# The last batch of a graph-attention kernel finished in four groups of tiles instead of eight single tiles

## The chip, the cores and the metric

The kernel runs on one core of a Trainium2 chip. The metric is the device time of one execution in microseconds (us). A core has a matrix engine (PE, with PEld for its weight loads), a vector engine (DVE), an activation engine (ACT), a general engine (POOL) and a queue engine that issues the transfers (SP). Each runs its own instruction stream, and they wait for each other through semaphores.

## What is computed

The input is `x` of 8 batches x 1024 nodes x 128 features and an adjacency matrix of 1024 x 1024 for each batch. For each batch:

```python
h = maximum(layernorm(x), 0)
Wh = h @ W.T
e = leaky_relu(Wh @ a1 [:, None] + Wh @ a2 [None, :], 0.2)
attention = softmax(where(adj > 0, e, -9e15), axis=-1)
out = x + elu(attention @ Wh)
```

elu(y) is y for positive y, and exp(y) - 1 for negative y.

## The kernel before

The 1024 nodes of a batch are 8 tiles of 128 rows. A batch is worked in two halves of the program. The first half makes `Wh`, the score factors and, for each of the 8 source tiles `jt`, a row block of unnormalised attention weights (`edge_weights`, DVE, 128 x 1024). The second half is `product`: for a target tile `i` and a source tile `jt`, PE multiplies 128 x 128 weights by the 128 x 129 tile `v` (128 features and a column that sums the weights) and adds up the 8 source tiles in PSUM. The eight sums lie in three banks, `acc0` (tiles 0 to 2), `acc1` (3 to 5) and `acc2` (6 and 7). Each `product` is two instructions in the profile, since the data are float32.

Batches 0 to 6 are finished as a whole while PE works on the batch behind them: DVE copies the sums to `num` and takes the reciprocal `rden` of the sum of weights, POOL multiplies (`divide`), ACT takes relu(-y) and then exp(-relu(-y)), DVE combines to elu, POOL adds `x` (`residual`), and SP stores 512 KB.

Batch 7 (`LAST`) has nothing behind it, so it is finished in another way. PE streams source tiles 0 to 3 for all targets, and then `finish_last_tiles` takes source tiles 4 to 7 for one target tile after another, in the order `LAST_ORDER` = 0, 3, 6, 1, 4, 7, 2, 5. From the fourth target on it waits until an earlier one is copied out of the bank that it is about to write (`last_copied`). Behind each target there is a chain of seven instructions on four engines:

1. `average` on DVE: copy to `num` (L539), reciprocal (L541), y = num * rden (L543, TENSOR_SCALAR).
2. ACT: relu(-y) (L383) and exp of it (L385), in `last_e`, which is the buffer `hT`.
3. `finish` on DVE: max(exp - 1, y) (L549, SCALAR_TENSOR_TENSOR).
4. POOL: add `x` (L276) into `last`, which is the buffer `xn`.
5. SP: store 64 KB (L210).

DVE's order is written out by hand: `average` of target k, and then `finish` of target k - 1.

At the end of the program every engine loads a flag (`unsafe`, L150), and branches (L151) over a general path that these inputs do not need, to a common end (L45: a drain and a barrier of all engines). SP waits for the landing of all stores (L225) on its way there.

Of the kernel before, what the change touches and what calls it, by code (L numbers as in the profile page):

```python
# [9 lines left out]
ALU = mybir.AluOpType  # L10
ACT = mybir.ActivationFunctionType
# [3 lines left out]
def graph_attention_kernel(nc, x, adj, adj_turned, params, out):  # L15
# [24 lines left out]
    LAST_ORDER = (0, 3, 6, 1, 4, 7, 2, 5)  # L40
# [4 lines left out]
    with ctx:  # L45
# [65 lines left out]
        last_y, last_neg, last_ey = sem("last_y"), sem("last_neg"), sem("last_ey")  # L111
        last_elu, last_res = sem("last_elu"), sem("last_res")
        last_stored = sems("last_stored", TILES)
# [56 lines left out]
        def bank_of(i):  # L170
            return acc[i // 3][:, (i % 3) * NW:(i % 3 + 1) * NW]

        @block.sync
        def _(sp):
# [32 lines left out]
            for k, i in enumerate(LAST_ORDER):  # L207
                cols = slice(i * D, (i + 1) * D)
                sp.wait_ge(last_res, k + 1)
                sp.dma_start(out[LAST, :, i], last[:, cols]).then_inc(last_stored[i], 16)  # L210
# [13 lines left out]
            for i in range(TILES):  # L224
                sp.wait_ge(last_stored[i], 16)  # L225

        @block.gpsimd
        def _(pool):
# [44 lines left out]
            for k, i in enumerate(LAST_ORDER):  # L273
                cols = slice(i * D, (i + 1) * D)
                pool.wait_ge(last_elu, k + 1)
                nc.gpsimd.tensor_tensor(last[:, cols], last_e[:, cols], x_of(LAST, i, i + 1), ALU.add).then_inc(last_res, 1)  # L276
# [8 lines left out]
        def _(act):  # L285
# [94 lines left out]
            for k, i in enumerate(LAST_ORDER):  # L380
                cols = slice(i * D, (i + 1) * D)
                act.wait_ge(last_y, k + 1)
                nc.scalar.activation(last_e[:, cols], y[:, cols], ACT.Relu, scale=-1.0).then_inc(last_neg, 1)  # L383
                act.wait_ge(last_neg, k + 1)
                nc.scalar.activation(last_e[:, cols], last_e[:, cols], ACT.Exp, scale=-1.0).then_inc(last_ey, 1)  # L385
# [32 lines left out]
        def _(dve):  # L418
# [118 lines left out]
            def average(k, i):  # L537
                dve.wait_ge(last_summed, k + 1)
                nc.vector.tensor_tensor(num[:, i], bank_of(i), tiny_row[:, LAST % 2], ALU.add).then_inc(last_copied, 1)  # L539
                dve.wait_ge(last_copied, k + 1)  # L540
                nc.vector.reciprocal(rden[:, i:i + 1], num[:, i, D:NW]).then_inc(last_rden, 1)  # L541
                dve.wait_ge(last_rden, k + 1)
                nc.vector.tensor_scalar(y[:, i * D:(i + 1) * D], num[:, i, 0:D], rden[:, i:i + 1], None,  # L543
                                        ALU.mult).then_inc(last_y, 1)

            def finish(k, i):
                cols = slice(i * D, (i + 1) * D)
                dve.wait_ge(last_ey, k + 1)
                nc.vector.scalar_tensor_tensor(last_e[:, cols], last_e[:, cols], -1.0, y[:, cols],  # L549
                                               ALU.add, ALU.max).then_inc(last_elu, 1)  # L550
# [6 lines left out]
            for k, i in enumerate(LAST_ORDER):  # L557
                average(k, i)
                if k > 0:
                    finish(k - 1, LAST_ORDER[k - 1])  # L560
            finish(TILES - 1, LAST_ORDER[-1])

            def general_batch(n):
                dve.wait_ge(stored, 16 * LAST)
                for i in range(TILES):
                    dve.wait_ge(last_stored[i], 16)
# [40 lines left out]
        def _(pe):  # L607
# [37 lines left out]
            def product(n, i, jt):  # L645
                return nc.tensor.matmul(bank_of(i), weights[:, jt, i * P:(i + 1) * P], v[:, n % 2, jt],  # L646
                                        start=jt == 0 and i % 3 == 0, stop=jt == TILES - 1, skip_group_check=True)
# [127 lines left out]
```

## Time and profile before

| | us |
|---|---|
| median of 3 runs (lowest, highest) | 170.37 (170.01, 170.47) |
| the profiled execution's own time | 170.28 |
| its span, from the first to the last instruction | 168.5 |
| PE busy | 154.3 (92%) |
| DVE busy | 142.3 (84%) |
| ACT busy | 108.1 (64%) |
| POOL busy | 63.1 (37%) |

The granted TensorE clock is full for nearly all of the span (mean 0.988). The span is 1.8 us shorter than the execution's own time; what a change takes from the end of the span comes off both. Times in the rows below are counted from the start of the span. An engine's name with a q behind it (DVEq) is its instruction sequencer: loads of registers, branches and waits stand there.

### The profile page before, as it was taken

The page shows a single profiled execution, that of the slowest core. Times are in us where ns is not written, and L with a number is a line of the kernel's source. Part 1 is how long each engine was busy: PE and PEld are TensorE (multiplying, and loading weights), DVE is VectorE, ACT ScalarE, POOL GpSimd, SP SyncE. Part 2 cuts the span into 40 slices and gives each one's busy share as a digit, 9 for nine tenths or more (in the row PEclk, how much of TensorE's full clock was granted, in tenths as well). Part 3 has the DMA queues.
Part 4 walks back from the last instruction along what each step waited for, and adds up shares of the span by engine and source line. Part 5 has one row for each costly group of instructions (what it writes and reads, how often), then busy time and mean ns, then how long its engine had stood idle before and what let it go on. Part 6 is the DMA issues. An engine that isn't in the chain of part 4 may idle for free.

```text
span 168.5 us, 3361 instructions
## 1 busy us (share of the span) xinstructions
PE 154.3 (92%) x1329; PEld 152.0 (90%) x1329; DVE 142.3 (84%) x264; ACT 108.1 (64%) x161; POOL 63.1 (37%) x50
## 2 busy tenths in 40 slices
PE   5688996999999999999999999999999999999920
PEld 5677996999999999999999999999999999899920
DVE  1756499799998999899989999899989538999980
ACT  3066999955965698486875597459748877050560
POOL 2431330405345164608062524525453116143441
PEclk9999999999999999999999999999999999999995
DMA  5999999999972999099925996299503000300321
GB/s 156 372 427 424 426 416 417 417 418 421 417 319 99 356 428 375 12 309 422 428 89 187 383 424 259 109 350 420 247 0 124 4 0 2 124 4 0 140 82 41
DMA packets 8371, 42.33 MB, mean 251 GB/s; under 512 B 928, under 2 KB 2080, under 8 KB 4384
## 3 DMA queue, kind: packets, MB, share of 16 engines
q1 hardware_dynamic: 8352, 42.08, 62.5%
q8 instruction: 12, 0.20, 0.5%
q14 instruction: 7, 0.06, 0.1%
HBM read 37.88 MB, written 4.19 MB: 250 GB/s over the span
## 4 chain that ended last, share of the span: by engine, by line
PE 71%; DVE 16%; ACT 4%; DMA 2%; issue 2%; SPq 0%; POOLq 0%; POOL 0%
PE acc L646 53%; DVE weights L464 7%; PE prep L623 7%; PE g_row L641 4%; PE prep L612 4%; DMA w_all<-in_params 2%; DVE y L543 2%; PE acc L681 2%; ACT hT L288 1%; DVE xn L438 1%; DVE num L539 1%; ACT edges L327 1%; PE prep L627 1%; DVE hT L549 1%; DVE stats L422 1%
## 5 line engine op out<-in xcount | busy, mean ns | idle before, releaser
L646 PE MATMUL acc<-v,weights 128*128 128x129 f32 x1024 | 119.7, 275 | 0.9 <-DVE weights L464 0.5
L646 PEld LDWEIGHTS acc<-v,weights 128*128 128x128 f32 x1024 | 117.0, 192 | 1.7 <-DVE weights L464 0.7
L464 DVE SCALAR_TENSOR_TENSOR weights<-g_row,q_col,edges 128x1024 f32<-128x1024 f32 x64 | 79.4, 1275 | 7.3 <-PE g_row L641 5.0
L327 ACT ACTIVATE edges<-adj_cols 128x2048 bf16<-128x2048 int32 x31 | 58.8, 1906 | 25.5 <-DVE weights L464 25.5
L236 POOL TENSOR_TENSOR v<-wh,b_col 128x1032 f32<-128x1032 f32 (+2 forms) x9 | 15.4, 1720 | 36.9 <-ACT b_col L321 36.9
L231 POOL TENSOR_TENSOR rstd<-var,neg_half 128x8 f32<-128x8 f32 (+1 forms) x9 | 13.5, 1503 | 40.0 <-DVE var L427 40.0
L438 DVE TENSOR_SCALAR xn<-xs,stats,rstd 128x128 f32<-128x128 f32 x64 | 22.8, 418 | 2.1 <-POOL rstd L231 2.1
L248 POOL TENSOR_TENSOR res<-ey,xs 128x1024 f32<-128x1024 f32 x7 | 16.5, 2356 | 12.8 <-DVE ey L483 12.8
L623 PE MATMUL prep<-w_all,hT 128*128 128x130 f32 x128 | 15.9, 276 | 0.5 <-ACT hT L288 0.5
L623 PEld LDWEIGHTS prep<-w_all,hT 128*128 128x128 f32 x128 | 15.0, 191 | 1.1 <-ACT hT L288 0.7
L242 POOL TENSOR_TENSOR y<-num,rden 128x1024 f32<-128x1024 f32 x7 | 13.3, 1897 | 7.0 <-DVE rden L479 7.0
L422 DVE BATCH_NORM_STATS2 stats<-xs 128x6 f32<-128x256 f32 x32 | 11.3, 414 | 4.0 <-DMA xs<-in_x 4.0
L288 ACT ACTIVATE hT<-prep 128x512 f32<-128x512 f32 x16 | 9.3, 584 | 7.8 <-PE prep L612 7.8
L332 ACT ACTIVATE ey<-y 128x1024 f32<-128x1024 f32 x7 | 7.4, 1058 | 7.0 <-POOL y L242 7.0
L303 ACT ACTIVATE wh<-prep 128x390 f32<-128x390 f32 (+1 forms) x24 | 9.6, 453 | 1.1 <-PE prep L623 0.7
L473 DVE TENSOR_TENSOR num<-acc,tiny_row 128x387 f32<-128x387 f32 (+1 forms) x21 | 10.1, 509 | 0.0
L612 PE MATMUL prep<-ident,xn 128*128 128x128 f32 x64 | 9.2, 291 | 0.0
L483 DVE SCALAR_TENSOR_TENSOR ey<-ey,y 128x1024 f32<-128x1024 f32 x7 | 8.5, 1214 | 0.0
L641 PE MATMUL g_row<-ident,g_col 128*128 128x128 f32 x64 | 8.4, 274 | 0.0
L612 PEld LDWEIGHTS prep<-ident,xn 128*128 128x128 f32 x64 | 8.1, 153 | 0.0
L334 ACT ACTIVATE ey<-ey 128x1024 f32<-128x1024 f32 x7 | 7.4, 1058 | 0.2
L641 PEld LDWEIGHTS g_row<-ident,g_col 128*128 128x128 f32 x64 | 7.1, 137 | 0.1
(46 smaller groups left out, 67.8 us busy)
## 6 DMA issues: line engine op xcount, KB each, us to landing
adj_cols<-in_adj_turned SPq DMA_DIRECT2D x31, 1024.0 KB, 12.6
xs<-in_x SPq DMA_DIRECT2D x7, 512.0 KB, 5.7
out<-res SPq DMA_DIRECT2D x7, 512.0 KB, 3.0
adj_cols<-in_adj_turned SPq DMA_DIRECT2D x2, 512.0 KB, 6.0
xs<-in_x SPq DMA_DIRECT2D x2, 256.0 KB, 2.9
out<-xn SPq DMA_DIRECT2D x8, 64.0 KB, 1.6
w_all<-in_params SPq DMA_DIRECT2D x1, 129.0 KB, 4.1
```

What stands on the lines that cost most here:

```text
L231: nc.gpsimd.tensor_tensor(rstd[:, t0:t1], var[:, t0:t1], neg_half[:, t0:t1], ALU.pow).then_inc(rstd_ready, 1)
L236: nc.gpsimd.tensor_tensor(v[:, n % 2, t0:t1], wh[:, n % 2, t0:t1, 2:2 + NW], b_col[:, t0:t1].unsqueeze(2).to_broadcast([P, t1 - t0, NW]), ...
L242: nc.gpsimd.tensor_tensor(tiles(y[:, :]), num[:, :, 0:D], spread(rden[:, :], TILES), ALU.mult).then_inc(y_ready, 1)
L248: nc.gpsimd.tensor_tensor(res[:, :], ey[:, :], xs[:, n], ALU.add).then_inc(res_ready, 1)
L327: nc.scalar.activation(edges[:, 2 * c:2 * c + 2], adj_cols[:, slot], ACT.Relu, scale=LARGE).then_inc(edges_ready, 1)
L422: last = nc.vector.bn_stats(stats[:, par, 2 * q:2 * q + 2].rearrange("p r s -> p (r s)"), pair)
L438: done = nc.vector.tensor_scalar(xn[:, t * D:(t + 1) * D], x_of(n, t, t + 1), stats[:, n % 2, t, 1:2], rstd[:, t:t + 1], ALU.subtract, ALU ...
L464: nc.vector.scalar_tensor_tensor(weights[:, jt], g_row[:, :], q_col[:, n % 2, jt:jt + 1], edges[:, jt], ALU.max, ALU.min).then_inc(weighte ...
L612: last = nc.tensor.transpose(prep[half][:, t * P:(t + 1) * P], xn[:, (half * HT + t) * D:(half * HT + t + 1) * D], ident[:, :])
L623: last = nc.tensor.matmul(bank[:, (t - t0) * UW:(t - t0 + 1) * UW], hT[:, t * P:(t + 1) * P], u[:, :], start=True, stop=True)
L641: last = nc.tensor.transpose(g_row[:, t * P:(t + 1) * P], g_col[:, t:t + 1].to_broadcast([P, P]), ident[:, :])
L646: return nc.tensor.matmul(bank_of(i), weights[:, jt, i * P:(i + 1) * P], v[:, n % 2, jt], start=jt == 0 and i % 3 == 0, stop=jt == TILES - ...
```

## The change

The targets are finished in four groups, tiles 0 to 2, 3 to 5, 6, and 7. Tile 7 gets a bank of its own (`prep1`), so a group is all that its bank holds, and PE no longer waits for a copy. out = elu(y) + x is computed as (exp(min(y, 0)) - 1) + (max(y, 0) + x). DVE copies and takes the reciprocals of a whole group and makes min(y, 0) in one instruction. ACT makes max(y, 0), tile by tile, for groups 0, 2 and 3, and DVE adds `x` to it; POOL makes max(y, 0) and adds `x` for group 1. ACT takes the exponential, and DVE puts both parts together, as the last arithmetic before the store.

```diff
@@ -37,7 +37,7 @@
     LAST = BATCHES - 1
     STREAMED = TILES - 2
     LAST_STREAMED = HT
-    LAST_ORDER = (0, 3, 6, 1, 4, 7, 2, 5)
+    LAST_GROUPS = ((0, 3), (3, 6), (6, 7), (7, 8))
 
     adj_t = adj.rearrange("b (t p) j -> b p t j", p=P)
...
@@ -167,7 +168,9 @@
         def spread(ap, n):
             return ap.unsqueeze(2).to_broadcast([P, n, D])
 
-        def bank_of(i):
+        def bank_of(i, n):
+            if n == LAST and i == TILES - 1:
+                return prep[1][:, 0:NW]
             return acc[i // 3][:, (i % 3) * NW:(i % 3 + 1) * NW]
 
         @block.sync
...
@@ -204,10 +207,9 @@
                         load_adj(n + 2, c)
                 if n > 0:
                     store(n - 1)
-            for k, i in enumerate(LAST_ORDER):
-                cols = slice(i * D, (i + 1) * D)
-                sp.wait_ge(last_res, k + 1)
-                sp.dma_start(out[LAST, :, i], last[:, cols]).then_inc(last_stored[i], 16)
+            for k, (t0, t1) in enumerate(LAST_GROUPS):
+                sp.wait_ge(last_out, k + 1)
+                sp.dma_start(out[LAST, :, t0:t1], tiles(last[:, t0 * D:t1 * D])).then_inc(last_stored[k], 16)
 
             def general_tile(n, r, t):
                 sp.dma_start(gen_adj, adj_t[bass.ds(n, 1), :, t:t + 1, :].rearrange("o p t j -> p (o t j)")
...
@@ -270,10 +272,15 @@
                     scale_rows(n + 1)
                 if n > 0:
                     residual(n - 1)
-            for k, i in enumerate(LAST_ORDER):
-                cols = slice(i * D, (i + 1) * D)
-                pool.wait_ge(last_elu, k + 1)
-                nc.gpsimd.tensor_tensor(last[:, cols], last_e[:, cols], x_of(LAST, i, i + 1), ALU.add).then_inc(last_res, 1)
+            t0, t1 = LAST_GROUPS[1]
+            cols = slice(t0 * D, t1 * D)
+            pool.wait_ge(last_rden, 2)
+            for i in range(t0, t1):
+                done = nc.gpsimd.tensor_scalar(y[:, i * D:(i + 1) * D], num[:, i, 0:D], rden[:, i:i + 1], 0.0,
+                                               ALU.mult, ALU.max)
+            done.then_inc(last_product, 1)
+            pool.wait_ge(last_product, 1)
+            nc.gpsimd.tensor_tensor(y[:, cols], y[:, cols], x_of(LAST, t0, t1), ALU.add).then_inc(last_z_pool, 1)
 
             def general_batch(n):
                 pool.wait_ge(gen_var, n + 1)
...
@@ -377,12 +384,16 @@
                     exp_shifted(n + 1)
                     mark_edges(n + 1, 2)
                     mark_edges(n + 1, 3)
-            for k, i in enumerate(LAST_ORDER):
-                cols = slice(i * D, (i + 1) * D)
-                act.wait_ge(last_y, k + 1)
-                nc.scalar.activation(last_e[:, cols], y[:, cols], ACT.Relu, scale=-1.0).then_inc(last_neg, 1)
-                act.wait_ge(last_neg, k + 1)
-                nc.scalar.activation(last_e[:, cols], last_e[:, cols], ACT.Exp, scale=-1.0).then_inc(last_ey, 1)
+            for k, (t0, t1) in enumerate(LAST_GROUPS):
+                cols = slice(t0 * D, t1 * D)
+                if k != 1:
+                    act.wait_ge(last_rden, k + 1)
+                    for i in range(t0, t1):
+                        done = nc.scalar.activation(y[:, i * D:(i + 1) * D], num[:, i, 0:D], ACT.Relu,
+                                                    scale=rden[:, i:i + 1])
+                    done.then_inc(last_pos, 1)
+                act.wait_ge(last_min, k + 1)
+                nc.scalar.activation(last_e[:, cols], last_e[:, cols], ACT.Exp).then_inc(last_exp, 1)
 
             def general_batch(n):
                 for half in range(2):
...
@@ -534,36 +545,57 @@
                 if n > 0:
                     elu(n - 1)
 
-            def average(k, i):
+            def average(k):
+                t0, t1 = LAST_GROUPS[k]
+                cols = slice(t0 * D, t1 * D)
+                src = bank_of(t0, LAST)
+                if t1 - t0 > 1:
+                    src = acc[t0 // 3][:, 0:(t1 - t0) * NW]
                 dve.wait_ge(last_summed, k + 1)
-                nc.vector.tensor_tensor(num[:, i], bank_of(i), tiny_row[:, LAST % 2], ALU.add).then_inc(last_copied, 1)
+                nc.vector.tensor_tensor(num[:, t0:t1], src.rearrange("p (t c) -> p t c", c=NW),
+                                        tiny_row[:, LAST % 2:LAST % 2 + 1, :].to_broadcast([P, t1 - t0, NW]),
+                                        ALU.add).then_inc(last_copied, 1)
                 dve.wait_ge(last_copied, k + 1)
-                nc.vector.reciprocal(rden[:, i:i + 1], num[:, i, D:NW]).then_inc(last_rden, 1)
+                nc.vector.reciprocal(rden[:, t0:t1], num[:, t0:t1, D]).then_inc(last_rden, 1)
                 dve.wait_ge(last_rden, k + 1)
-                nc.vector.tensor_scalar(y[:, i * D:(i + 1) * D], num[:, i, 0:D], rden[:, i:i + 1], None,
-                                        ALU.mult).then_inc(last_y, 1)
-
-            def finish(k, i):
-                cols = slice(i * D, (i + 1) * D)
-                dve.wait_ge(last_ey, k + 1)
-                nc.vector.scalar_tensor_tensor(last_e[:, cols], last_e[:, cols], -1.0, y[:, cols],
-                                               ALU.add, ALU.max).then_inc(last_elu, 1)
+                nc.vector.scalar_tensor_tensor(tiles(last_e[:, cols]), num[:, t0:t1, 0:D], 0.0,
+                                               spread(rden[:, t0:t1], t1 - t0), ALU.min, ALU.mult).then_inc(last_min, 1)
+
+            def add_row(k, count):
+                t0, t1 = LAST_GROUPS[k]
+                cols = slice(t0 * D, t1 * D)
+                dve.wait_ge(last_pos, count)
+                nc.vector.tensor_tensor(y[:, cols], y[:, cols], x_of(LAST, t0, t1), ALU.add).then_inc(last_z, 1)
+
+            def add_exponential(k, semaphore, count):
+                t0, t1 = LAST_GROUPS[k]
+                cols = slice(t0 * D, t1 * D)
+                dve.wait_ge(last_exp, k + 1)
+                dve.wait_ge(semaphore, count)
+                nc.vector.scalar_tensor_tensor(last[:, cols], last_e[:, cols], -1.0, y[:, cols],
+                                               ALU.add, ALU.add).then_inc(last_out, 1)
 
             dve.wait_ge(smax_filled, 1)
             nc.vector.tensor_reduce(smax_all[:, :], prep[0][:, 0:P], AX.X, ALU.max).then_inc(smax_known, 1)
             dve.wait_ge(smax_known, 1)
             nc.vector.tensor_scalar(unsafe[:, :], smax_all[:, :], SAFE_SCORE, None, ALU.is_gt).then_inc(unsafe_ready, 1)
             dve.wait_ge(y_ready, LAST)
-            for k, i in enumerate(LAST_ORDER):
-                average(k, i)
-                if k > 0:
-                    finish(k - 1, LAST_ORDER[k - 1])
-            finish(TILES - 1, LAST_ORDER[-1])
+            average(0)
+            add_row(0, 1)
+            add_exponential(0, last_z, 1)
+            average(1)
+            average(2)
+            average(3)
+            add_exponential(1, last_z_pool, 1)
+            add_row(2, 2)
+            add_exponential(2, last_z, 2)
+            add_row(3, 3)
+            add_exponential(3, last_z, 3)
 
             def general_batch(n):
                 dve.wait_ge(stored, 16 * LAST)
-                for i in range(TILES):
-                    dve.wait_ge(last_stored[i], 16)
+                for k in range(len(LAST_GROUPS)):
+                    dve.wait_ge(last_stored[k], 16)
                 pair_statistics(n, 0, 0, PAIRS).then_inc(gen_stats, 1)
                 dve.wait_ge(gen_stats, n + 1)
                 nc.vector.tensor_scalar(var[:, :], stats[:, 0, :, 2], D * EPS, None, ALU.add).then_inc(gen_var, 1)
...
@@ -643,8 +675,9 @@
                 last.then_inc(g_filled, 1)
 
             def product(n, i, jt):
-                return nc.tensor.matmul(bank_of(i), weights[:, jt, i * P:(i + 1) * P], v[:, n % 2, jt],
-                                        start=jt == 0 and i % 3 == 0, stop=jt == TILES - 1, skip_group_check=True)
+                alone = n == LAST and i == TILES - 1
+                return nc.tensor.matmul(bank_of(i, n), weights[:, jt, i * P:(i + 1) * P], v[:, n % 2, jt],
+                                        start=jt == 0 and (i % 3 == 0 or alone), stop=jt == TILES - 1, skip_group_check=True)
 
             def sum_source(n, jt):
                 pe.wait_ge(weighted, TILES * n + jt + 1)
...
@@ -668,12 +701,12 @@
                             last.then_inc(num_summed, 1)
 
             def finish_last_tiles():
-                for k, i in enumerate(LAST_ORDER):
-                    wait(pe, last_copied, k - len(BANKS) + 1)
-                    for jt in range(LAST_STREAMED, TILES):
-                        if k == 0:
-                            pe.wait_ge(weighted, TILES * LAST + jt + 1)
-                        last = product(LAST, i, jt)
+                for k, (t0, t1) in enumerate(LAST_GROUPS):
+                    for i in range(t0, t1):
+                        for jt in range(LAST_STREAMED, TILES):
+                            if i == 0:
+                                pe.wait_ge(weighted, TILES * LAST + jt + 1)
+                            last = product(LAST, i, jt)
                     last.then_inc(last_summed, 1)
 
             def warm(count):
```

PE's order in the last batch, before. The rows are those from source tiles 4 to 7 on; `acc0` to `acc2` are the banks.

```order
365 L646 MATMUL acc0<-v,weights 128x129 [waits weighted] x4
366 L646 MATMUL acc1<-v,weights 128x129 x4
367 L646 MATMUL acc2<-v,weights 128x129 x4
368 L646 MATMUL acc0<-v,weights 128x129 [waits last_copied]
369 L646 MATMUL acc0<-v,weights 128x129 x3
370 L646 MATMUL acc1<-v,weights 128x129 [waits last_copied]
371 L646 MATMUL acc1<-v,weights 128x129 x3
```

The same place now:

```order
368 L679 MATMUL acc0<-v,weights 128x129 [waits weighted] x4
369 L679 MATMUL acc0<-v,weights 128x129 x8
370 L679 MATMUL acc1<-v,weights 128x129 x12
371 L679 MATMUL acc2<-v,weights 128x129 x4
372 L679 MATMUL prep1<-v,weights 128x129 x4
```

The bank changes three times instead of seven, and the waits for `last_copied` are gone.

DVE's order for the first three targets of the last batch, before (`hT` is `last_e`):

```order
179 L539 TENSOR_TENSOR num<-acc0,tiny_row 128x129 [waits last_summed,y_ready]
180 L541 RECIPROCAL rden<-num 128x1 [waits last_copied]
181 L543 TENSOR_SCALAR y<-num,rden 128x128 [waits last_rden]
182 L539 TENSOR_TENSOR num<-acc1,tiny_row 128x129 [waits last_summed]
183 L541 RECIPROCAL rden<-num 128x1 [waits last_copied]
184 L543 TENSOR_SCALAR y<-num,rden 128x128 [waits last_rden]
185 L549 SCALAR_TENSOR_TENSOR hT<-hT,y 128x128 [waits last_ey]
```

The end of DVE's order now, from the copy of group 1 on (L555 copy, L559 reciprocal, L561 min(y, 0), L568 `add_row`, L575 `add_exponential`). First the three `average`:

```order
184 L555 TENSOR_TENSOR num<-acc1,tiny_row 128x387 [waits last_summed]
185 L559 RECIPROCAL rden<-num 128x3 [waits last_copied]
186 L561 SCALAR_TENSOR_TENSOR hT<-num,rden 128x384 [waits last_rden]
187 L555 TENSOR_TENSOR num<-acc2,tiny_row 128x129 [waits last_summed]
188 L559 RECIPROCAL rden<-num 128x1 [waits last_copied]
189 L561 SCALAR_TENSOR_TENSOR hT<-num,rden 128x128 [waits last_rden]
190 L555 TENSOR_TENSOR num<-prep1,tiny_row 128x129 [waits last_summed]
191 L559 RECIPROCAL rden<-num 128x1 [waits last_copied]
192 L561 SCALAR_TENSOR_TENSOR hT<-num,rden 128x128 [waits last_rden]
```

and behind them, down to the flag, the five that end the batch:

```order
193 L575 SCALAR_TENSOR_TENSOR xn<-hT,y 128x384 [waits last_z_pool,last_exp]
194 L568 TENSOR_TENSOR y<-y,xs 128x128 [waits last_pos]
195 L575 SCALAR_TENSOR_TENSOR xn<-hT,y 128x128 [waits last_z,last_exp]
196 L568 TENSOR_TENSOR y<-y,xs 128x128 [waits last_pos]
197 L575 SCALAR_TENSOR_TENSOR xn<-hT,y 128x128 [waits last_z,last_exp]
198 L151 TENSOR_LOAD unsafe [waits unsafe_ready]
```

All three groups' `average` now stand ahead of the wait for POOL (`last_z_pool`), and DVE, not POOL, has the last arithmetic instruction. The line numbers of the changed kernel are those of its own file; the flag and the branch are L151 and L152 there.

## Rows read from the trace of the kernel before

**Rows 1.** Timeline of PE and PEld: start us, duration us, then the instructions, merged.
```profile
141.90 3.74 PE L646 MATMUL acc<-v,weights 128*128 128x129 f32 x32
...
146.83 14.36 PE L646 MATMUL acc<-v,weights 128*128 128x129 f32 x122 [0.42 <-DVE num L473]
...
157.17 3.83 PEld L646 LDWEIGHTS acc<-v,weights 128*128 128x128 f32 x32 [0.22 <-DVE num L539]
```

**Rows 2.** Timeline of POOL and DVE where the last batch's first target begins.
```profile
154.47 2.35 POOL L248 TENSOR_TENSOR res<-ey,xs 128x1024 f32<-128x1024 f32 x1 [5.15 <-DVE ey L483]
...
154.71 0.29 DVE L539 TENSOR_TENSOR num<-acc,tiny_row 128x129 f32<-128x129 f32 x1
155.04 0.16 DVE L541 RECIPROCAL rden<-num 128x1 f32<-128x1 f32 x1
155.24 1.68 DVE L543 TENSOR_SCALAR y<-num,rden 128x128 f32<-128x128 f32 x1
156.83 0.28 DVE L539 TENSOR_TENSOR num<-acc,tiny_row 128x129 f32<-128x129 f32 x1
```

**Rows 3.** Timeline of the last two targets, to the last arithmetic.
```profile
162.46 0.29 DVE L539 TENSOR_TENSOR num<-acc,tiny_row 128x129 f32<-128x129 f32 x1
...
162.98 0.29 DVE L543 TENSOR_SCALAR y<-num,rden 128x128 f32<-128x128 f32 x1
163.18 0.28 DVE L549 SCALAR_TENSOR_TENSOR hT<-hT,y 128x128 f32<-128x128 f32 x1
...
163.98 0.29 DVE L549 SCALAR_TENSOR_TENSOR hT<-hT,y 128x128 f32<-128x128 f32 x1 [0.52 <-ACT hT L385]
164.35 0.45 POOL L276 TENSOR_TENSOR xn<-hT,xs 128x128 f32<-128x128 f32 x1 [0.36 <-DVE hT L549]
```

**Rows 4.** The branch over the general path (L151): duration ns min/median/max, start us.
```profile
L151 PEldq COMPARE_BRANCH  x1: 3554/3554/3554, 160.9 to 160.9; - x1
L151 ACTq COMPARE_BRANCH  x1: 45/45/45, 164.4 to 164.4; - x1
L151 DVEq COMPARE_BRANCH  x1: 72/72/72, 164.9 to 164.9; - x1
```

**Rows 5.** The common end (L45), same columns.
```profile
L45 ACTq DRAIN  x1: 8/8/8, 164.6 to 164.6; - x1
...
L45 SPq DRAIN  x1: 7/7/7, 167.9 to 167.9; - x1
L45 DVEq DRAIN  x1: 63/63/63, 168.2 to 168.2; - x1
```

**Rows 6.** Time from issue to landing of the last batch's eight stores (L210).
```profile
DMA to landing us min/median/max: 1.6/1.6/2.9
```

**Rows 7.** Durations of single instructions over the whole span, ns min/median/max.
```profile
L483 DVE SCALAR_TENSOR_TENSOR ey<-ey,y x7: 1211/1214/1216, 49.4 to 153.2; 128x1024 f32<-128x1024 f32 x7
...
L473 DVE TENSOR_TENSOR num<-acc,tiny_row x21: 414/550/561, 35.6 to 146.7; 128x387 f32<-128x387 f32 x14, 128x258 f32<-128x258 f32 x7
...
L248 POOL TENSOR_TENSOR res<-ey,xs x7: 2348/2357/2362, 50.7 to 154.5; 128x1024 f32<-128x1024 f32 x7
...
L236 POOL TENSOR_TENSOR v<-wh,b_col x9: 617/1912/1916, 16.3 to 138.4; 128x1032 f32<-128x1032 f32 x7, 128x258 f32<-128x258 f32 x1, 128x774 f32<-128x774 f32 x1
...
L293 ACT ACTIVATE hsum_wide<-ones,hsum x8: 492/494/500, 12.6 to 129.6; 128x128 f32<-128x128 f32 x8
...
L385 ACT ACTIVATE hT<-hT x8: 309/310/310, 157.3 to 163.6; 128x128 f32<-128x128 f32 x8
```

**Rows 8.** Timeline: a batch's layer norm on DVE beside POOL, and its second half later.
```profile
59.74 1.90 POOL L242 TENSOR_TENSOR y<-num,rden 128x1024 f32<-128x1024 f32 x1
...
60.35 2.15 DVE L438 TENSOR_SCALAR xn<-xs,stats,rstd 128x128 f32<-128x128 f32 x4
...
63.76 1.10 DVE L438 TENSOR_SCALAR xn<-xs,stats,rstd 128x128 f32<-128x128 f32 x4
```

**Rows 9.** The costliest lines of POOL: busy us and mean ns of one.
```profile
L231 POOL TENSOR_TENSOR rstd<-var,neg_half 128x8 f32<-128x8 f32 (+1 forms) x9 | 13.5, 1503 | 40.0 <-DVE var L427 40.0
```

More of the change, by code:

```diff
@@ L110, in graph_attention_kernel @@
         last_summed, last_copied, last_rden = sem("last_summed"), sem("last_copied"), sem("last_rden")
-        last_y, last_neg, last_ey = sem("last_y"), sem("last_neg"), sem("last_ey")
-        last_elu, last_res = sem("last_elu"), sem("last_res")
-        last_stored = sems("last_stored", TILES)
+        last_min, last_exp, last_pos = sem("last_min"), sem("last_exp"), sem("last_pos")
+        last_product, last_z, last_z_pool = sem("last_product"), sem("last_z"), sem("last_z_pool")
+        last_out = sem("last_out")
+        last_stored = sems("last_stored", len(LAST_GROUPS))
         smax_found = sem("smax_found")
@@ L223, in _ @@
             sp.wait_ge(stored, 16 * LAST)
-            for i in range(TILES):
-                sp.wait_ge(last_stored[i], 16)
+            for k in range(len(LAST_GROUPS)):
+                sp.wait_ge(last_stored[k], 16)
         @block.gpsimd
@@ L556, in _ @@
             dve.wait_ge(y_ready, LAST)
-            for k, i in enumerate(LAST_ORDER):
-                average(k, i)
-                if k > 0:
-                    finish(k - 1, LAST_ORDER[k - 1])
-            finish(TILES - 1, LAST_ORDER[-1])
+            average(0)
[9 more added lines that the diff above has]
+            add_exponential(3, last_z, 3)
             def general_batch(n):
                 dve.wait_ge(stored, 16 * LAST)
-                for i in range(TILES):
-                    dve.wait_ge(last_stored[i], 16)
+                for k in range(len(LAST_GROUPS)):
+                    dve.wait_ge(last_stored[k], 16)
                 pair_statistics(n, 0, 0, PAIRS).then_inc(gen_stats, 1)
```

## The prediction

> **What bounds the kernel now.** I read the timeline of PE first. In the last batch PE runs without a real gap from 146.83 to 161.19 us [rows 1], so up to there PE is the bound, and the change takes no matmul away. What it can win is a small wait of PE, and the tail behind PE: from 161.19 to the span's end at 168.5 are 7.3 us.
>
> PE's own pace: 32 instructions in 3.74 us without a wait [rows 1], the last of them 0.28 long, so one each 0.112 us, and 0.9 us for a target's eight. At that pace the 122 instructions from 146.83 on would end at 146.83 + 121 x 0.112 + 0.28 = 160.6. PE ended 0.5 later, because the targets' copies came late: 0.22 of it stands in the weight loads' row. DVE began the first target at 154.71, but its TENSOR_SCALAR (L543) took 1.68 us where later ones take 0.29 [rows 2, 3]. It ended at 156.92, 0.10 after POOL's `residual` (154.47 + 2.35 = 156.82). From the second target's copy at 156.83 to the eighth's at 162.46 DVE takes 0.94 us a target, no less than PE's pace, so it never makes the loss good: the last copy starts 1.3 after PE's end [rows 1 to 3].
>
> Then the last chain: copy, reciprocal, product, two on ACT, L549 to 164.27, POOL's addition to 164.80 [rows 3].
>
> What ends the span is not the obvious store. Each engine branches over the general path and drains. ACT's branch is at 164.4 and its drain at 164.6; DVE's branch is at 164.9 and its drain only at 168.2; PE's branch took 3.55 us [rows 4, 5]. So on DVE the way past the general path costs 3.3 us in which nothing is computed. SP, behind the last landing, drains at 167.9, and DVE 0.3 later, so DVE's is the last [rows 5]. DVE's exit starts at the end of its own last instruction, 164.27: from there to 168.49 are 4.2 us. SP's starts at POOL's end, 164.80, and takes 3.1 us to its drain. **The span's end now is DVE's last instruction plus 4.2.** POOL's last addition is not on it.
>
> **The change part by part.** The work moves on to DVE, so I lay out DVE's instructions in their new order. Costs:
> - One that needs the one before starts 0.04 after its end (154.71 + 0.29 to 155.04 [rows 2]); one that doesn't starts 0.09 before it (162.98 + 0.29 to 163.18 [rows 3]).
> - DVE, 384 columns: 128 take 0.285 and 1024 take 1.214 [rows 3, 7], so 0.55; the copy of 387 is 0.56 at most [rows 7]. The reciprocal stays near 0.17 [rows 2].
> - ACT, 128 columns scaled by a vector: 0.31 without a vector, 0.49 with two [rows 7], so 0.40 with one; three in a row 0.4 x 3 - 0.18 = 1.0.
> - POOL, sum of two full tiles: 0.45 for 128 and 2.357 for 1024 [rows 3, 7], 1.00 for 384.
> - POOL's TENSOR_SCALAR stands nowhere in the trace. The nearest is a product with a value per row: 258 columns 0.617 and 1032 columns 1.912 [rows 7], thus 0.185 + 1.67 ns a column, 0.40 for 128. From below it is the 0.185 alone; from above 1.5, POOL's dearest small instruction [rows 9]. I take 0.40, since that row multiplies one tile by one value per row, as the new one does, and the 1.5 is a power.
>
> Group 0. PE's waits are gone. 40 instructions stand behind group 0, so it is summed at 160.6 - 4.5 = 156.15; with 0.1 for the release and rounding, DVE copies from 156.3 to 156.86, has the reciprocals at 157.07, and makes min(y, 0) from 157.10. ACT's three end at 158.1, DVE adds x to 158.7 and combines to 159.27. L543's stall of 1.4 us goes for good: its instruction is gone, and POOL is free from 156.82. But it buys little: DVE now waits for a group of three in its place, and then for ACT.
>
> Group 1 was summed at 158.9, so DVE is the late one again. Copy 159.18 to 159.74, reciprocals to 159.95, min(y, 0) 159.98 to 160.53. POOL could begin at 160.02, 0.07 after the reciprocals.
>
> Here comes the question that decides. L543 reads `num` and `rden` and was held until POOL ended [rows 2]; four layer norm instructions took 2.15 us beside POOL and 1.10 later [rows 8]. The copy that reads a bank was not held beside the same POOL instruction (0.29 [rows 2]). Never does a DVE instruction with two full tiles from SBUF run beside POOL in this trace. The new min(y, 0) is such a one, with L543's own operands, so I take it as held and holding. By the Trainium skill (SBUF — State Buffer, Who interferes with whom) a DVE instruction with two SBUF inputs and an instruction of GpSimd (POOL) that reads SBUF exclude each other for their whole length, whoever comes first. By that rule the sum is the one that follows here; without it, it is the first rival's.
>
> Held: POOL's first product gets through after 160.53 and ends with its 0.21 for the columns at 160.74, the second at 161.10. DVE in the meantime copied tile 6 (160.44 to 160.73, reciprocal to 160.93); its min waits from 160.97 for 161.10 and ends 0.13 later, and POOL's third product ends at 161.45. POOL's addition runs 161.50 to 162.50. DVE copies tile 7 (161.15 to 161.44, reciprocal to 161.64), and its min waits from 161.68 for 162.50 and ends at 162.63. PE (160.6) and ACT are long done.
>
> Then DVE alone: combine group 1 from 162.54, add and combine tile 6, add and combine tile 7. In starts and ends from there: 0.46, 0.75; 0.79, 1.07; 0.98, 1.27; 1.31, 1.59. DVE ends at 164.13, against 164.27 before: 0.14 earlier.
>
> The stores: the last is issued at DVE's end instead of POOL's, 0.7 earlier, lands 1.6 to 2.9 later [rows 6], and hides behind DVE's exit of 4.2; without that cover it would need 3.1. Four stores instead of eight, and group 1's 192 KB, lie ahead of it and are hidden too. PE's earlier end (0.5) is worth nothing, since DVE comes to groups 1 to 3 late. The second set of waits on DVE's combine costs at most some hundredths. Sum: 170.28 - 0.14 = 170.14 for the profiled execution; the median of the runs is 0.09 above that execution, too little to act on. Forecast: 170.1, no change that counts.
>
> **The rivals.**
> 1. *DVE and POOL don't hold each other.* For it: the reciprocal, SBUF alone, ran beside POOL in 0.16 [rows 2]; against it: L543. POOL's three products end at 160.02 + 1.12 = 161.14, its addition at 162.19, DVE combines from 162.21 and ends at 163.80: 0.47 less, 169.8. If POOL's products cost the 0.185 alone, DVE's own order is the limit (161.88), and it is 169.5. By the Trainium skill (GPSIMD Engine Reference, When to use GPSIMD) one-input work on GpSimd (POOL) goes at roughly line rate; that would put a product between the two, near 0.3 us, and this rival near 169.5.
> 2. *DVE's exit gets short.* DVE has fewer instructions, so the branch and its target lie elsewhere in its code; ACT's branch costs 0.2, and if DVE's does too, SP's 3.1 sets the end: 164.13 + 3.1 + 0.3 = 167.5, 1.0 less, 169.3 (168.0 if the store lands in 1.6). Against it: the general path that DVE jumps over is about as long as before.
> 3. *POOL's product is dear: slower.* Group 1's combine waits for POOL, and four instructions behind it, the exit too. Each 0.1 more for a product is 0.3 at the end. At twice my price, 0.8, it is 171.3; it gets slower than can be mistaken from 0.62 a product on; at 1.5 it would be 173.4. Against it: no plain product in the trace costs so much.
>
> **How the numbers follow.** What a measurement can tell here is 0.3%, 0.5 us. Chances: forecast (held) 0.42; rival 1 0.30, half of it beyond 0.5 us; rival 2 0.08; rival 3 0.12; something else, either way, 0.08. Faster: 0.03 + 0.17 + 0.07 + 0.04 = 0.31, and I say 0.33; slower 0.03 + 0.10 + 0.03 = 0.16; the same 0.51. The forecast's own range is 169.8 to 170.5 (a product of 0.3 to 0.5). The range of 169.2 to 171.0 takes in rival 1 and half of rivals 2 and 3.
>
> **What would show it.** PE without a gap to 160.6 and group copies from 156.3 and 159.2: the first steps. POOL's first product starting near 160.0 and lasting longer than the next, and the min of tile 7 lasting some 0.9 us: held; all three products alike and that min at 0.29: rival 1. POOL's product in its own row: its price. DVE's drain 3.3 after its branch: the exit. Wrong I'd be above all if POOL's product isn't near 0.40, if the two don't hold each other, or if DVE's end doesn't carry the span's.

## The result: 0.5% slower, and the profile after

The changed kernel takes 171.14 us (median of 20 runs) against 170.31 for the kernel before (20 runs); the ratio is 1.0052, with a 95% interval of 1.0035 to 1.0070. The forecast was 170.1 and no change that counts, with 169.2 to 171.0 as the wider range; 171.14 lies outside both. The profiled execution took 171.06, its span is 169.3. One kernel among the experiments below, the one with the later min(y, 0), was profiled in a slow execution (2.7 us over its median), so only durations and holds are read from that profile and four of its cells in the table are empty.

The first view is the timeline of the last batch in the changed kernel: start us, duration us, engine, line. L555 is DVE's copy, L559 its reciprocal, L561 min(y, 0), L568 the addition of x, L575 the combination; L392 and L396 are ACT's max and exponential; L279 and L283 are POOL's product and addition.

```profile
156.12 0.56 DVE L555 TENSOR_TENSOR num<-acc,tiny_row 128x387 f32<-128x387 f32 x1 [1.57 <-PE acc L679]
...
156.93 0.98 ACT L392 ACTIVATE y<-num,rden 128x128 f32<-128x128 f32 x3 [5.67 <-DVE rden L559]
...
158.60 0.56 DVE L575 SCALAR_TENSOR_TENSOR xn<-hT,y 128x384 f32<-128x384 f32 x1
159.08 0.56 DVE L555 TENSOR_TENSOR num<-acc,tiny_row 128x387 f32<-128x387 f32 x1
...
159.42 1.06 PE L679 MATMUL prep<-v,weights 128*128 128x129 f32 x8
159.67 0.18 DVE L559 RECIPROCAL rden<-num 128x3 f32<-128x3 f32 x1
159.88 0.56 DVE L561 SCALAR_TENSOR_TENSOR hT<-num,rden 128x384 f32<-128x384 f32 x1
159.95 2.52 POOL L279 TENSOR_SCALAR y<-num,rden 128x128 f32<-128x128 f32 x3 [3.35 <-DVE rden L559]
...
160.87 0.29 DVE L561 SCALAR_TENSOR_TENSOR hT<-num,rden 128x128 f32<-128x128 f32 x1
...
161.60 0.29 DVE L561 SCALAR_TENSOR_TENSOR hT<-num,rden 128x128 f32<-128x128 f32 x1
...
162.55 0.99 POOL L283 TENSOR_TENSOR y<-y,xs 128x384 f32<-128x384 f32 x1
163.64 0.56 DVE L575 SCALAR_TENSOR_TENSOR xn<-hT,y 128x384 f32<-128x384 f32 x1 [1.75 <-POOL y L283]
164.12 0.28 DVE L568 TENSOR_TENSOR y<-y,xs 128x128 f32<-128x128 f32 x1
164.51 0.29 DVE L575 SCALAR_TENSOR_TENSOR xn<-hT,y 128x128 f32<-128x128 f32 x1
164.72 0.29 DVE L568 TENSOR_TENSOR y<-y,xs 128x128 f32<-128x128 f32 x1
165.11 0.29 DVE L575 SCALAR_TENSOR_TENSOR xn<-hT,y 128x128 f32<-128x128 f32 x1
```

Read it from the end. DVE ends at 165.40, where it ended at 164.27 before [rows 3]. Ahead of its last five instructions it waited 1.75 us, and the name behind the arrow is POOL's addition. That could not start before POOL's three products, which took 2.52 us together. In the summary of the products' line (ns min/median/max) one, at 1077, stands out from two of about 740; it is the first:

```profile
L279 POOL TENSOR_SCALAR y<-num,rden x3: 737/743/1077, 159.9 to 161.7; 128x128 f32<-128x128 f32 x3
```

The exit answers to [rows 4, 5]. First the branch, then the common end:

```profile
L152 DVEq COMPARE_BRANCH  x1: 72/72/72, 166.0 to 166.0; - x1
```

```profile
L45 SPq DRAIN  x1: 7/7/7, 167.5 to 167.5; - x1
L45 DVEq DRAIN  x1: 62/62/62, 169.0 to 169.0; - x1
```

SP is through with the stores at 167.5, 0.4 earlier than before, and DVE drains 1.5 us behind it. The stores have 1.5 us of room here; DVE's late end is what the span carries.

### The profile page after: what moved, and what is told of

It is laid out like the page before. It is cut to its first block, busy times and chain, and to the rows that moved or that the text cites. A ratio compares the mean times of both kernels' runs of the same rounds, so it can differ in the third digit from the quotient of the medians.

```text
span 169.3 us, 3335 instructions
## 1 busy us (share of the span) xinstructions
PE 153.5 (91%) x1329; PEld 151.7 (90%) x1329; DVE 140.3 (83%) x251; ACT 106.2 (63%) x154; POOL 63.1 (37%) x46
## 4 chain that ended last, share of the span: by engine, by line
PE 76%; DVE 9%; ACT 5%; DMA 2%; issue 2%; POOL 2%; SPq 0%; POOLq 0%; DVEq 0%
PE acc L679 58%; PE prep L655 7%; DVE weights L475 4%; PE g_row L673 4%; PE prep L644 4%; DMA w_all<-in_params 2%; PE acc L714 2%; POOL y L279 1%; ACT hT L295 1%; DVE xn L449 1%; ACT edges L334 1%; DVE xn L575 1%; PE prep L659 1%; DVE stats L433 1%; DVE num L555 1%
## 5 line engine op out<-in xcount | busy, mean ns | idle before, releaser
L679 PE MATMUL acc<-v,weights 128*128 128x129 f32 x1008 | 118.1, 275 | 0.9 <-DVE weights L475 0.5
L679 PEld LDWEIGHTS acc<-v,weights 128*128 128x128 f32 x1008 | 115.4, 192 | 1.4 <-DVE weights L475 0.7
```

The source lines that it names most:

```text
L679: return nc.tensor.matmul(bank_of(i, n), weights[:, jt, i * P:(i + 1) * P], v[:, n % 2, jt], start=jt == 0 and (i % 3 == 0 or alone), stop ...
```

## The experiments

All but two, which ran once, were timed in turn with the kernel before, in sessions in which that kernel's own median was 170.15 to 170.35; so the ratios compare them better than the medians do. One measure serves for most of them: how long after PE's last matmul DVE's last arithmetic instruction ends ("between" in the table). It leaves out the few tenths by which executions differ ahead of the last batch. (In the kernel before PE itself is held up 0.5 us, so 3.1 there stands for 3.6.)

| kernel | median us | ratio to before (95%) | PE's end | DVE's end | between | span | outside the span |
|---|---|---|---|---|---|---|---|
| before | 170.15 to 170.35 | | 161.19 | 164.28 | 3.1 | 168.5 | 1.8 |
| changed | 171.14 | 1.0052 (1.0035 to 1.0070) | 160.48 | 165.40 | 4.9 | 169.3 | 1.8 |
| ACT makes all max(y, 0) | 169.88 | 0.9988 (0.9967 to 1.0008) | 160.98 | 164.38 | 3.4 | 168.7 | 1.9 |
| and no POOL | 170.28 | 1.0019 (0.9992 to 1.0045) | 160.47 | 164.22 | 3.7 | 168.0 | 2.3 |
| min(y, 0) later | 171.00 | 1.0037 (1.0009 to 1.0065) | | | | | 1.8 |
| before, no exit | 169.13 | 0.9916 (0.9887 to 0.9945) | 160.76 | 163.84 | 3.1 | 166.6 | 2.2 |
| changed, no exit | 169.18 | 0.9931 (0.9902 to 0.9960) | 160.22 | 165.14 | 4.9 | 167.2 | 2.0 |
| before, early elu | 168.94 | 0.9918 (0.9888 to 0.9948) | 160.67 | 162.70 | 2.0 | 166.7 | 1.8 |
| groups, no min | 169.82 | 0.9984 (0.9965 to 1.0004) | 161.20 | 164.46 | 3.3 | 168.5 | 2.3 |
| singles, no POOL | 168.55 | 0.9918 (0.9892 to 0.9943) | 160.46 | 162.21 | 1.8 | 166.2 | 2.3 |

The last column is the median, over all executions, of the time less the span. In the three kernels where POOL has no instruction in the last batch it is 2.2 to 2.4 in each of their 30 executions, where the kernel before has 1.7 to 1.9. So it isn't true of these three that what is taken from the end of the span comes off the time as a whole: they give 0.45 us of it back. Why was not tried.

**Take the products from POOL.** In the changed kernel, ACT makes max(y, 0) for group 1 too, and POOL only adds x:

```diff
-                if k != 1:
-                    act.wait_ge(last_rden, k + 1)
-                    for i in range(t0, t1):
+                act.wait_ge(last_rden, k + 1)
+                for i in range(t0, t1):
...
-            pool.wait_ge(last_rden, 2)
-            for i in range(t0, t1):
-                done = nc.gpsimd.tensor_scalar(y[:, i * D:(i + 1) * D], num[:, i, 0:D], rden[:, i:i + 1], 0.0,
-                                               ALU.mult, ALU.max)
-            done.then_inc(last_product, 1)
-            pool.wait_ge(last_product, 1)
+            pool.wait_ge(last_pos, 2)
...
```

(The cut part makes DVE's counts for tiles 6 and 7 follow.)

> ACT makes max(y, 0) for group 1 as well, and POOL only adds x. Theory A (POOL's three products, 2.5 us where 1.1 was forecast, are the whole loss): ACT's three end at 160.85, POOL's addition at 161.9, DVE combines group 1 at 161.9 instead of 163.64 and ends 1.7 us earlier than in the changed kernel: near 169.4, 0.5% under the kernel before. Rival B (finishing three tiles at once is itself the loss, POOL only a part): DVE ends less than 0.8 earlier and the time stays at or over the kernel before's 170.3.

Measured 169.88 and 0.9988: the loss is gone, but the 0.5% gain that I expected is not there. DVE ends 1.5 us closer to PE (3.4 for 4.9), where I expected 1.7. What is missing there stands in the timeline of POOL and DVE:

```profile
161.44 1.07 POOL L278 TENSOR_TENSOR y<-y,xs 128x384 f32<-128x384 f32 x1 [4.35 <-ACT y L386]
...
162.10 0.56 DVE L555 SCALAR_TENSOR_TENSOR hT<-num,rden 128x128 f32<-128x128 f32 x1
162.62 0.56 DVE L569 SCALAR_TENSOR_TENSOR xn<-hT,y 128x384 f32<-128x384 f32 x1
```

DVE's last min(y, 0) takes 0.56 instead of 0.29: it ends at 162.66, 0.15 behind POOL's addition (162.51). POOL's sum of two tiles held it. The larger part of what is missing comes behind DVE's end: the exit took 4.3 in this execution, not the 3.9 of the changed kernel.

**Take POOL out.** As above, and DVE adds x to group 1:

```diff
-            add_exponential(1, last_z_pool, 1)
+            add_row(1, 2)
+            add_exponential(1, last_z, 2)
...
```

> As the first, but DVE adds x to group 1 too; POOL does nothing in the last batch. Theory A: DVE's own order is the limit, its addition runs 161.8 to 162.4, it ends near 164.2, 1.2 us earlier than in the changed kernel: near 169.9. Rival B: no faster than the kernel before, 170.3 or over.

Measured 170.28, 1.0019: not to be told from the kernel before, 0.4 over what theory A gave. DVE's end is where it was expected (164.22), 1.2 less than in the changed kernel, and the span ends as early as that makes it (168.0); the 0.4 is the time outside the span. So without POOL's products nothing of the loss stands out from the intervals, and Theory A holds for that; but what is left of the groups is no gain. There DVE is the limit: it never waits from group 1's copy on. Its last six, none with a wait in front:

```profile
161.80 0.55 DVE L560 TENSOR_TENSOR y<-y,xs 128x384 f32<-128x384 f32 x1
162.46 0.56 DVE L567 SCALAR_TENSOR_TENSOR xn<-hT,y 128x384 f32<-128x384 f32 x1
162.93 0.29 DVE L560 TENSOR_TENSOR y<-y,xs 128x128 f32<-128x128 f32 x1
163.32 0.29 DVE L567 SCALAR_TENSOR_TENSOR xn<-hT,y 128x128 f32<-128x128 f32 x1
163.53 0.29 DVE L560 TENSOR_TENSOR y<-y,xs 128x128 f32<-128x128 f32 x1
163.92 0.29 DVE L567 SCALAR_TENSOR_TENSOR xn<-hT,y 128x128 f32<-128x128 f32 x1
```

**POOL's product by itself.** Three more of them, behind batch 6's `divide`; their output is not used:

```diff
+                if n == LAST:
+                    for i in range(3):
+                        nc.gpsimd.tensor_scalar(probe[:, i], x_of(LAST, i, i + 1), neg_half[:, i:i + 1], 0.0,
+                                                ALU.mult, ALU.max)
```

> Three more products of POOL of the same form (128x128, one value per row, multiply and max with 0) run near 149 us, when POOL is idle and DVE runs only instructions with one full SBUF input. Their result is not used. Price: 0.72 each if that is POOL's own price for it, 0.40 if the last batch's surroundings made it dear. The 0.34 that the first of the last batch takes more than the other two: if DVE's min(y, 0) held it, it stays at 1.08 in the last batch and the three here are alike; if it is a cost of the first use of this instruction, the first here has it and the last batch's first takes 0.74. Time like the changed kernel's.

The lines of the extra products and of the last batch's (ns min/median/max):

```profile
L274 POOL TENSOR_SCALAR probe<-xs,neg_half x3: 716/716/720, 148.9 to 150.3; 128x128 f32<-128x128 f32 x3
...
L284 POOL TENSOR_SCALAR y<-num,rden x3: 742/743/1075, 159.8 to 161.6; 128x128 f32<-128x128 f32 x3
```

0.72 is POOL's own price, the first use costs nothing more, and in the last batch the first is still at 1.08. The time (170.94, one run) is that of the changed kernel.

**DVE's min(y, 0) of group 1 behind tile 6's reciprocal.** `average` now ends before its last instruction, which becomes `minimum` (group 0's follows its `average` at once):

```diff
             average(1)
             average(2)
+            minimum(1)
+            minimum(2)
             average(3)
+            minimum(3)
...
```

> DVE makes group 1's min(y, 0) behind tile 6's copy and reciprocal, so that POOL's first product starts beside instructions with at most one full SBUF input. Held by min(y, 0): the first product takes 0.74 instead of 1.08, POOL and DVE end 0.3 us earlier, near 170.8; the min may then be held itself behind a product and take up to 1.2. A cost of the first use or of POOL's start: 1.08 and the time stay.

The first product is at 0.72 now, so it was DVE's 384-column min that had held it for 0.35:

```profile
L279 POOL TENSOR_SCALAR y<-num,rden x3: 722/818/825, 162.7 to 164.2; 128x128 f32<-128x128 f32 x3
```

The other way round there was no hold. This is DVE's timeline, where group 1's min starts inside POOL's first product (162.71 to 163.43) and tile 6's as that product ends, the first 0.58 long and the second 0.32:

```profile
162.91 0.82 DVE L565 SCALAR_TENSOR_TENSOR hT<-num,rden 128x384 f32<-128x384 f32 x2
```

The later products pay 0.1 each instead, so POOL's three take 2.32 for 2.52. In time that is 1.0037 for 1.0052, which the intervals don't tell apart.

**The exit taken away,** in the kernel before and in the changed one. The branch and the general path are left out on all engines:

```diff
         def general_path(eng, batch, tile, end=None):
+            return
```

> The kernel before without the branch and the general path behind it on all engines; the reference's result for these inputs needs neither. Theory (the span ends with DVE's exit, 4.2 us behind its last instruction): that exit falls away and SP's last landing sets the end, which without the engines' late loading of instructions comes near 166.5; the span ends near 167.2 to 167.6, 0.9 to 1.3 us earlier, time near 169.2. Rival (the stores set the end and DVE's late drain only stands beside them): under 0.5 us less.

> The changed kernel in the same way. Theory: its last store is issued at 165.43 and lands at 167.0; without DVE's exit of 3.9 the span ends near 167.5 instead of 169.3, time near 169.3. So the changed kernel loses about its whole disadvantage against the kernel before without the exit, since it is DVE's late end that the exit carries to the span's end. Rival: as above, under 0.5 us less, and the changed kernel stays 0.8 over its partner.

Measured 0.9916 and 0.9931: 1.2 to 1.4 us off the kernel before, 2.0 off the changed one. Both end in the same place, 169.13 and 169.18, as expected, though DVE's end is as late as ever in the changed kernel (4.9 behind PE). The drains of the changed kernel without the exit, and its stores:

```profile
L45 DVEq DRAIN  x1: 303/303/303, 164.9 to 164.9; - x1
L45 SPq DRAIN  x1: 7/7/7, 167.0 to 167.0; - x1
L213 SPq DMA_DIRECT2D out<-xn x4: 332/332/333, 158.9 to 165.2; - x4
```

SP's is 0.5 earlier than with the exit (167.5), DVE's 4.1 (169.0), and the span is 2.1 shorter. The same in the kernel before:

```profile
L45 SPq DRAIN  x1: 7/7/7, 166.3 to 166.3; - x1
L211 SPq DMA_DIRECT2D out<-xn x8: 332/332/333, 158.1 to 164.4; - x8
```

The kernel before alone would not show it, since there the last landing comes earlier as well: SP's drain moved from 167.9 to 166.3. Nor is DVE's late end free without the exit. It reaches the end through the last store, issued at 165.2 for 164.4, and in the two profiled executions 0.6 of it is left in the span; in the medians the difference is inside the intervals.

**The kernel before with L543 as another instruction.**

```diff
-                nc.vector.tensor_scalar(y[:, i * D:(i + 1) * D], num[:, i, 0:D], rden[:, i:i + 1], None,
-                                        ALU.mult).then_inc(last_y, 1)
+                nc.vector.scalar_tensor_tensor(y[:, i * D:(i + 1) * D], num[:, i, 0:D], 1.0,
+                                               rden[:, i:i + 1].to_broadcast([P, D]),
+                                               ALU.mult, ALU.mult).then_inc(last_y, 1)
```

> The kernel before with L543 as SCALAR_TENSOR_TENSOR, with rden spread over the columns: one-element-a-cycle, two SBUF inputs, 0.29 either way. If POOL's sum of two tiles holds back a DVE instruction with two SBUF inputs (in the run where POOL only adds x, one took 0.56 instead of 0.29), the first one takes 1.6 as before and nothing changes. If it holds back only the fast mode of TENSOR_SCALAR, it takes 0.29, DVE is no longer 1.3 us late, and the span ends 1.0 to 1.3 earlier.

Timeline of POOL and DVE:

```profile
154.17 2.36 POOL L248 TENSOR_TENSOR res<-ey,xs 128x1024 f32<-128x1024 f32 x1 [5.15 <-DVE ey L483]
...
154.93 1.74 DVE L543 SCALAR_TENSOR_TENSOR y<-num,rden 128x128 f32<-128x128 f32 x1
```

It is held, to 156.67, 0.14 behind POOL's end. Nothing changed (170.12, one run): the stall of [rows 2] is no matter of TENSOR_SCALAR, and a SCALAR_TENSOR_TENSOR with the same two inputs from SBUF waits just so.

**The kernel before with that stall moved away.** Batch 6's elu stands ahead of batch 7's last edge weights, so POOL's `residual` runs earlier:

```diff
                 edge_weights(n, 6)
+                if n == LAST:
+                    elu(n - 1)
                 edge_weights(n, 7)
...
-                if n > 0:
+                if 0 < n < LAST:
                     elu(n - 1)
```

> The kernel before with batch 6's elu on DVE moved ahead of batch 7's last edge weights, so that POOL's residual of batch 6 runs near 153.3 to 155.7 and not 154.5 to 156.8. Theory (the 1.4 us for which DVE's L543 is held behind POOL are what makes DVE late all through the last batch in the kernel before, and DVE's end carries the span's): L543's first takes 0.5 instead of 1.68, DVE ends 0.9 to 1.0 earlier, time near 169.3, under both kernels. Rival (PE sets the pace and the end's lateness comes from the chain of the last tile): the same time within 0.3.

Measured 0.9918, 168.94. Timeline of POOL and DVE at the first two targets:

```profile
152.76 2.36 POOL L248 TENSOR_TENSOR res<-ey,xs 128x1024 f32<-128x1024 f32 x1 [3.96 <-DVE ey L483]
...
155.05 0.29 DVE L545 TENSOR_SCALAR y<-num,rden 128x128 f32<-128x128 f32 x1
...
155.35 0.29 DVE L541 TENSOR_TENSOR num<-acc,tiny_row 128x129 f32<-128x129 f32 x1
```

POOL is not quite done (155.12) when L545 starts, and it takes 0.29 all the same. The second target's copy starts at 155.35, not 156.83 [rows 2]. DVE ends 2.0 behind PE instead of 3.1. The price, a wait of PE of 0.2 us for the edge weights, is small:

```profile
153.93 6.74 PE L648 MATMUL acc<-v,weights 128*128 128x129 f32 x58 [0.21 <-DVE weights L464]
```

**Groups without min(y, 0).** The groups as in the run without POOL. ACT takes exp(y) straight from the sums, without the min; an exponential over 1 is cut off by DVE in the combination, and the -1 moves into the addition of x:

```diff
+                for i in range(t0, t1):
+                    done = nc.scalar.activation(last_e[:, i * D:(i + 1) * D], num[:, i, 0:D], ACT.Exp,
+                                                scale=rden[:, i:i + 1])
+                done.then_inc(last_exp, 1)
...
-                nc.vector.scalar_tensor_tensor(last[:, cols], last_e[:, cols], -1.0, y[:, cols],
-                                               ALU.add, ALU.add).then_inc(last_out, 1)
+                nc.vector.scalar_tensor_tensor(last[:, cols], last_e[:, cols], 1.0, y[:, cols],
+                                               ALU.min, ALU.add).then_inc(last_out, 1)
...
```

> The changed kernel's four groups without POOL and without DVE's min(y, 0): ACT makes max(y, 0) and exp(y) straight from the sums for all groups, DVE adds (max(y, 0) - 1) + x and then min(exp(y), 1). DVE has two instructions less of 0.55 and two of 0.29. Theory (DVE's instructions behind PE's end are the rest of the loss once POOL is out): DVE ends near 163.3 instead of 165.4, now behind ACT, time near 169.3, under the kernel before. Rival (groups of three can't do better than the kernel before): 170.0 to 170.5, as in the two runs that took work from POOL.

A miss: 0.9984, not under the kernel before by more than its interval, and DVE ends 3.3 behind PE where 2.8 was expected. ACT's and DVE's timeline at group 1:

```profile
160.81 0.98 ACT L384 ACTIVATE y<-num,rden 128x128 f32<-128x128 f32 x3 [1.31 <-DVE rden L553]
...
161.70 0.97 ACT L388 ACTIVATE hT<-num,rden 128x128 f32<-128x128 f32 x3
161.83 0.56 DVE L559 SCALAR_TENSOR_TENSOR y<-y,xs 128x384 f32<-128x384 f32 x1
...
162.71 0.56 DVE L566 SCALAR_TENSOR_TENSOR xn<-hT,y 128x384 f32<-128x384 f32 x1 [0.32 <-ACT hT L388]
```

What DVE no longer does, ACT does tile by tile, in 1.9 us for a group of three, and DVE waits for it with all of group 1 still to be combined. The 0.45 outside the span comes on top.

**Singles without POOL.** The early elu, single tiles in the old order, and the new formula in the form of the run before; per tile ACT makes two, DVE copy, the previous tile's (max(y, 0) - 1) + x, reciprocal, and the previous tile's combination:

```diff
-                average(k, i)
+                copy_last(k, i)
                 if k > 0:
+                    add_row(k - 1, LAST_ORDER[k - 1])
+                invert(k, i)
+                if k > 0:
                     finish(k - 1, LAST_ORDER[k - 1])
...
```

> Single tiles in the order of the kernel before, batch 6's elu early as in the run before, and the last batch in the new formula without POOL: DVE copy, reciprocal, (max(y, 0) - 1) + x, and min(exp(y), 1) + that; ACT makes max(y, 0) and exp(y) from the sums. Behind PE's end one tile is left: copy, reciprocal, ACT's two, DVE's two, 1.6 us. Theory: DVE ends near 162.4 where the kernel before has 164.3; with DVE's exit of 4.2 the span ends near 166.6 and the time is 168.4 to 168.8, at or under the run with the early elu alone. Rival: DVE's four instructions a tile (0.9 us) and ACT's exit or the stores set the end, no gain over the early elu alone (168.9).

Measured 168.55, 0.9918. The last tile on ACT and DVE (PE ended at 160.46):

```profile
160.49 0.29 DVE L536 TENSOR_TENSOR num<-acc,tiny_row 128x129 f32<-128x129 f32 x1
...
161.09 0.40 ACT L379 ACTIVATE y<-num,rden 128x128 f32<-128x128 f32 x1 [0.20 <-DVE rden L540]
161.40 0.39 ACT L380 ACTIVATE hT<-num,rden 128x128 f32<-128x128 f32 x1
161.52 0.29 DVE L545 SCALAR_TENSOR_TENSOR y<-y,xs 128x128 f32<-128x128 f32 x1
161.92 0.29 DVE L552 SCALAR_TENSOR_TENSOR xn<-hT,y 128x128 f32<-128x128 f32 x1
```

DVE's end (162.21) and the span (166.2) are 0.2 and 0.4 under what was expected. Against the early elu alone the profile shows 0.3 us less between PE and DVE and 0.5 less span, but 0.45 comes back outside the span and the ratios are the same, so whether it is faster than that stays open. Both beat both kernels.

## Why the prediction was wrong

The step that failed is the price of POOL's product: "I take 0.40". It is 0.72, by itself and beside DVE. The row it was taken from multiplies a full tile by spread values in one TENSOR_TENSOR; the new instruction is another one, and the trace held no sample of it. The prediction's own rival 3 has the rule, 0.3 us at the end for each 0.1: with 0.72 that is 1.0 more than the forecast, 171.1, and the measured median is 171.14. That it is so close is in part luck: DVE lost 0.3 more than the rule says, and the exit was 0.3 shorter. I gave this rival 0.12, against a bound from above of 1.5.

By the other steps:

- *PE without a wait, group copies on time.* Right. PE ends at 160.48 (160.6 foreseen), the copies start at 156.12 and 159.08 (156.3 and 159.2). ACT's three take 0.98 (1.0), the mins 0.56 and 0.29. As foreseen, PE's earlier end is worth nothing.
- *DVE and POOL hold each other.* Half right. POOL's first product was held by DVE's min (1.08 for 0.72), as the run with the later min shows; I had foreseen 0.32 for it and it is 0.35. But tile 6's min was not held by the products; I had it wait. What holds DVE is POOL's sum of two tiles: 1.74 for 0.29 in one run, 0.56 for 0.29 in another. In the changed kernel that sum starts only after the last min, so that hold didn't occur. The Trainium skill (SBUF — State Buffer, Who interferes with whom), by which either holds the other for its whole length, agrees with POOL's first product, held by the min, and with DVE behind POOL's sum. For a min that starts while a POOL product runs the measurement says otherwise: the 384-column one took 0.58 for 0.56, and tile 6's, in the changed kernel, its usual 0.29.
- *POOL's third product ends at 161.45, its addition at 162.50.* 162.47 and 163.54, 1.0 late; this is the missed term.
- *DVE's last five take 1.59.* 1.76. A combination, which waits on two semaphores, starts 0.10 after the addition that it needs, not 0.04; this comes twice in the five, and once more ahead of them, behind POOL.
- *DVE ends at 164.13.* 165.40, 1.27 late: 1.04 for POOL's end, 0.06 for the start behind it, and 0.17 for the five.
- *DVE's last instruction carries the span's end, 4.2 behind it.* The mechanism is right: without the exit the changed kernel lost its 0.8 us against the kernel before, down to what the intervals don't tell apart. The size was 3.9 here, since DVE's way from branch to drain took 2.9 instead of 3.2. In all the profiles with the exit it is 3.8 to 4.3. What sets it was not tried. That spread is as large as the smaller differences between the kernels. And without POOL (168.0) SP drains at 167.7, together with DVE, so there the stores have no room left.
- *The stores are hidden, the stall of L543 buys little.* Right for this kernel. What the stall is worth in the kernel before: 1.4 us, by the run with the early elu.

In sum, for the spans: -0.14 foreseen, +1.27 for DVE's end, -0.34 for the exit gives +0.79, and 168.5 became 169.3.

The change put DVE, which was already late behind PE, in charge of more full-width work and of a wait for POOL in the middle of its queue. Without POOL's products it breaks even, within the intervals. The gain lay elsewhere in the kernel before, in one hold of 1.4 us, and needs one moved instruction.

## What to carry to other kernels

Price an instruction by its own opcode on its own engine. Where the trace has none, let the range reach to what the opcode could cost, and ask who is queued behind it: here five instructions and the whole exit. And look for one overlong instance of a short instruction; to take the 1.68 among 0.29s away gained 0.8%, where the whole change lost 0.5%.

## What the runs showed of the hardware

- POOL's TENSOR_SCALAR with a value per row, multiply and max, takes 0.72 us for 128x128 float32, more than its sum of two such tiles (0.45 [rows 3]). The Trainium skill (GPSIMD Engine Reference, When to use GPSIMD) has one-input work at roughly line rate, which is near 0.3 us by the estimate in rival 1. This trace shows more than twice that; only one size ran, so how much of the 0.72 goes by the column is not shown.
- ACT with a scale value per row takes 0.39 to 0.40 for 128 columns, where 0.31 stands without, and three in a row 0.98.
- An engine that branches over a long piece of code that is not run can need 3 us before its next instruction (DVE 2.8 to 3.3, PE's branch 3.4 to 4.1), and another (ACT) 0.2 at the same branch. At a program's end this is in the time.
- With no instruction on POOL in the last batch, the time outside the span is 2.2 to 2.4 us, else 1.7 to 2.0 where the exit stands. Why is not shown.
